# A four-phase decoder kernel: batches written out, weight loads placed later, router matmuls spread over units

## The edit

`over_batches` no longer uses a loop: every batch is written out, with constants where registers stood. The weight loads lent by the last batch of an attention phase, all issued in slot 0 before, go to slots 5, 8 and 15 (f0) and to slots 5, 7 and 15 (f1); the shift rows of that batch are moved in slots 4, 14 and 24. In f1 the 24 matmuls of the router, before all behind unit 9, are issued six at a time behind units 7 to 10; the turns of x go from units 6 and 7 to 5 and 6, the router's vector work from unit 9 to 10, the turn of its weights from unit 13 to 14.

```diff
--- before.py
+++ after.py
@@ -231,15 +231,8 @@
 
 
 def over_batches(eng, body, peeled=0):
-
-
-    body(0, 0, False, True)
-    with eng.Fori(0, (B - 2 - peeled) // 2) as it:
-        for p in range(2):
-            body(it * 2 + (1 + p), (1 + p) % 2, True, True)
-    for n in range(B - 1 - peeled, B - 1):
-        body(n, n % 2, True, True)
-    body(B - 1, (B - 1) % 2, True, False)
+    for n in range(B):
+        body(n, n % 2, n > 0, n + 1 < B)
 
 
 SLOTS = NG * GROUP_UNITS
@@ -1244,13 +1237,16 @@
     banks.close()
 
 
-    def load_first(sp):
+    def load_set(sp, s):
         sp.wait_ge(before.signals["read"], before.signals["read_count"])
-        for s in range(SETS):
-            cols = slice(s * SET, (s + 1) * SET)
-            sp.dma_start(raw[0][:, :, cols], load_weight_rows(w_gate[:, cols])).then_inc(w_in[s], 16)
-            sp.dma_start(raw[1][:, :, cols], load_weight_rows(w_up[:, cols])).then_inc(w_in[s], 16)
+        cols = slice(s * SET, (s + 1) * SET)
+        sp.dma_start(raw[0][:, :, cols], load_weight_rows(w_gate[:, cols])).then_inc(w_in[s], 16)
+        sp.dma_start(raw[1][:, :, cols], load_weight_rows(w_up[:, cols])).then_inc(w_in[s], 16)
+
+    def load_first_x(sp):
         sp.dma_start(x_in[:], batch_rows(x_dram, 0)).then_inc(x_loaded, 16)
+
+    def load_down(sp):
         sp.dma_start(raw_down[:], w_down.rearrange("(s p j) n -> p s j n", s=SETS, j=FOUR)).then_inc(down_in, 16)
 
     def split_piece(s, piece):
@@ -1503,7 +1499,8 @@
         for what in last_steps():
             step(B, (B - 1) % 2, what)
 
-    early = {("sync", 0): [load_first]}
+    early = {("sync", 5): [lambda sp: load_set(sp, 0)], ("sync", 8): [lambda sp: load_set(sp, 1)],
+             ("sync", 15): [load_first_x, load_down]}
     for i in range((SETS + 1) * FOUR):
         s, piece = divmod(i, FOUR)
         early["gpsimd", 5 * (2 + i // 3) + i % 3] = [lambda pool, s=s, piece=piece: split_high(pool, s, piece)]
@@ -1536,7 +1533,7 @@
     RING = 3
     LAG = 2
 
-    TURN_AT, LOGITS_AT, COMB_AT = 6, 9, 13
+    TURN_AT, LOGITS_AT, COMB_AT = 5, 7, 14
     SUM_AT, STATS_AT, SCALE_AT = LAG - 1, LAG, LAG + 1
     ROUTE_STEPS = 7
     PAIRS = E // 2
@@ -1654,8 +1651,6 @@
         sp.wait_ge(before.signals["read"], before.signals["read_count"])
         sp.dma_start(router_in[:], w_router).then_inc(router_loaded, 16)
         sp.dma_start(x_in[:], batch_rows(x_dram, 0)).then_inc(x_loaded, 16)
-        for i in range(RAW):
-            load_weights(sp, i)
 
     def comb_first(sp):
         store_comb(sp, 0, 0)
@@ -1756,7 +1751,7 @@
                 if has_next:
                     if TURN_AT <= i < TURN_AT + HC:
                         scalar_turn_x(act, n + 1, 1 - par, i - TURN_AT)
-                    if i == LOGITS_AT:
+                    if i == LOGITS_AT + TT - 1:
                         scalar_logits(act, n + 1)
                     if i == COMB_AT:
                         scalar_turn_comb(act, n + 1, 1 - par)
@@ -1874,16 +1869,17 @@
             last = nc.tensor.transpose(misc[:, t * P:(t + 1) * P], x_in[:, t, c * P:(c + 1) * P], k.ident[:])
         last.then_inc(xT_psum, 1)
 
-    def tensor_logits(pe, m, par):
+    def tensor_logits(pe, m, par, tiles=range(TT)):
         pe.wait_ge(xT_lo, (m + 1) * HC)
-        for t in range(TT):
+        for t in tiles:
             tokens = slice(t * P, (t + 1) * P)
             for a, b in ((0, 0), (1, 0), (0, 1)):
                 for c in range(HC):
                     last = nc.tensor.matmul(misc[:, t * E:(t + 1) * E], xT[a][par][:, c, tokens], router[b][:, c, :],
                                             start=t == 0 and a == b and c == 0, stop=b == 1 and c == HC - 1,
                                             skip_group_check=True)
-        last.then_inc(logits_psum, 1)
+        if t == TT - 1:
+            last.then_inc(logits_psum, 1)
 
     def tensor_turn_comb(pe, m):
         pe.wait_ge(route_step, (m + 1) * ROUTE_STEPS)
@@ -1930,8 +1926,8 @@
                 if has_next:
                     if TURN_AT <= i < TURN_AT + HC:
                         tensor_turn_x(pe, n + 1, 1 - par, i - TURN_AT)
-                    if i == LOGITS_AT:
-                        tensor_logits(pe, n + 1, 1 - par)
+                    if LOGITS_AT <= i < LOGITS_AT + TT:
+                        tensor_logits(pe, n + 1, 1 - par, (i - LOGITS_AT,))
                     if i == COMB_AT:
                         tensor_turn_comb(pe, n + 1)
 
@@ -1955,7 +1951,8 @@
         nc.vector.tensor_tensor(router[1][:], misc[:, 0:HC * E].rearrange("p (c e) -> p c e", e=E),
                                 router[0][:].bitcast(F32), ALU.subtract).then_inc(router_lo, 1)
 
-    early = {("sync", 0): [load_first], ("sync", 38): [comb_first],
+    early = {("sync", 5): [load_first], ("sync", 7): [lambda sp: load_weights(sp, 0)],
+             ("sync", 15): [lambda sp: load_weights(sp, 1)], ("sync", 38): [comb_first],
              ("gpsimd", 15): [lambda pool: pool_split_weights(pool, 0)],
              ("vector", 22): [lambda dve: vector_split_weights(dve, 0)],
              ("gpsimd", 20): [lambda pool: pool_split_weights(pool, 1)],
```

## The computation

```python
x = _layernorm(x + _L0_attn_ref(x, W_qkv, b_qkv, W_dense, b_dense))  # 16 heads of 16, causal softmax
x = _layernorm(x + _L0_ffn_ref(x, w_gate, w_up, w_down))   # silu(x@g)*(x@u), the 2 largest |h| of each 4 kept, @down
x = _layernorm(x + _L1_attn_ref(x, Wq, Wk, Wv, Wo))        # 16 query heads, 4 key/value heads, causal softmax
x = _layernorm(x + _L1_ffn_ref(x, gate_w, Wg, Wu, Wd, sWg, sWu, sWd))
# the last one, per token:
#   w = sigmoid(x @ gate_w.T); the 8 largest of 16 kept, divided by their sum, times 2.5
#   out = (silu(x@sWg) * (x@sWu)) @ sWd  +  sum over e of w[e] * ((silu(x@Wg[e]) * (x@Wu[e])) @ Wd[e])
```

## Baseline

| what | value |
|---|---|
| time, median of 3 runs | 1854.1 us (1845.92 to 1856.95) |
| the profiled execution | 1850.93 us, span 1849.2 us |
| PE (TensorE matmul) busy | 1733.0 us, 94% of the span |
| DVE / ACT / POOL busy | 63% / 48% / 30% |
| chain that ended last | PE 73%, DVE 10%, issue 5%, ACT 4%, DMA 3% |
| instructions | 34128 |

### One profiled run, no edit

The page is one execution under the profiler, slowest core; times in us unless marked ns, Lnnn a source line. Parts: engine busy times, 40 slices in busy tenths (PEclk is TensorE's granted clock), DMA queues, the critical chain, the costliest instruction groups (busy, mean ns, idle before and its releaser), DMA issues.

```text
span 1849.2 us, 34128 instructions
## 1 busy us (share of the span) xinstructions
PE 1733.0 (94%) x11314; PEld 1312.1 (71%) x11314; DVE 1156.4 (63%) x3577; ACT 882.6 (48%) x1556; POOL 549.6 (30%) x698
## 2 busy tenths in 40 slices
PE   5999999987999999689989999889999999999997
PEld 3566566654788878556656665578888888888886
DVE  4788788875677777778878887255333434333332
ACT  1566666663444343256656666343433333333332
POOL 2123233344233342412222223123232323323232
PEclk8799999997999999789999999789999999999999
DMA  4334333340111221322333322342131112123110
GB/s 121 82 94 106 92 97 97 85 140 24 46 36 34 68 66 35 87 76 77 91 86 88 88 77 71 114 137 76 69 116 70 70 59 69 60 69 115 59 69 12
DMA packets 106222, 144.46 MB, mean 78 GB/s; under 512 B 10969, under 2 KB 74409, under 8 KB 106025
## 3 DMA queue, kind: packets, MB, share of 16 engines
q1 hardware_dynamic: 106056, 142.37, 26.4%
HBM read 79.32 MB, written 17.04 MB: 52 GB/s over the span
## 4 chain that ended last, share of the span: by engine, by line
PE 73%; DVE 10%; issue 5%; ACT 4%; DMA 3%; SPq 2%; POOL 2%; DVEq 0%; ACTq 0%; POOLq 0%
PE f_out L1908 11%; PE f_gate L1897 10%; PE f_up L1897 10%; PE a_t L1009 9%; PE a_work L923 9%; PE a_o L1026 8%; PE a_s L997 3%; PE f_out L1491 3%; SPq L555 2%; DVE a_masked L844 2%; PE a_misc L1045 2%; PE f_gate L1458 2%; PE f_up L1458 2%; PE a_misc L1038 1%; PE f_misc L1883 1%
## 5 line engine op out<-in xcount | busy, mean ns | idle before, releaser
L844 DVE CUSTOM_DVE_ANT_0 a_masked<-a_s,key_mask 128x512 bf16<-128x512 f32 (+3 forms) x1024 | 453.5, 486 | 109.1 <-PE a_s L997 101.4
L743 ACT ACTIVATE a_probs<-a_t 128x512 f32<-128x512 f32 x640 | 359.3, 594 | 209.3 <-PE a_t L1009 205.5
L644 POOL TENSOR_SCALAR_AFFINE_SELECT a_probs<-a_probs 128x256 f32<-128x256 f32 (+1 forms) x384 | 174.3, 486 | 594.3 <-ACT a_probs L743 594.3
L997 PE MATMUL a_s<-a_k_stack,a_q_stack 64*128 64x512 f32 (+3 forms) x1024 | 307.2, 383 | 19.9 <-DMA a_k_stack<-a_pk_hi 10.1
L1703 POOL TENSOR_TENSOR f_hT_lo<-f_hidden,f_hT_hi 128x512 fp32r<-128x512 f32 x144 | 185.5, 1288 | 443.0 <-ACT f_hT_hi L1753 443.0
L1009 PE MATMUL a_t<-a_q_stack,a_k_stack 64*128 64x512 f32 (+3 forms) x1024 | 280.7, 368 | 15.1 <-issue 5.3
L1009 PEld LDWEIGHTS a_t<-a_q_stack,a_k_stack 64*128 64x128 f32 x1024 | 161.7, 192 | 173.1 <-ACT a_probs L743 89.2
L1840 DVE TENSOR_TENSOR f_silu<-f_silu,f_comb_rows 128x512 f32<-128x512 f32 x128 | 93.8, 733 | 243.2 <-ACT f_silu L1750 243.1
L1753 ACT ACTIVATE f_hT_hi<-f_hidden 128x512 fp32r<-128x512 f32 x144 | 91.1, 633 | 254.8 <-DVE f_hidden L1847 252.0
L1026 PE MATMUL a_o<-a_probs,a_v_ones 128*32 128x512 f32 (+3 forms) x2048 | 188.0, 465 | 12.4 <-POOL a_probs L644 12.4
L997 PEld LDWEIGHTS a_s<-a_k_stack,a_q_stack 64*128 64x128 f32 x1024 | 169.3, 196 | 39.9 <-DVE a_row_max L844 22.9
(11 more groups left out here) (195 smaller groups left out, 3452.6 us busy)
## 6 DMA issues: line engine op xcount, KB each, us to landing
f_comb_rows<-comb_rows SPq DMA_DIRECT2D x64, 512.0 KB, 5.4
a_q_stack<-a_pk_hi SPq DMA_DIRECT2D x128, 128.0 KB, 2.7
a_q_stack<-a_pk_lo SPq DMA_DIRECT2D x64, 128.0 KB, 2.7
a_k_stack<-a_pk_hi SPq DMA_DIRECT2D x64, 128.0 KB, 2.7
stream<-a_normed SPq DMA_DIRECT2D x16, 512.0 KB, 2.9
f_x_in<-stream SPq DMA_DIRECT2D x16, 512.0 KB, 4.8
f_x_res<-stream SPq DMA_DIRECT2D x16, 512.0 KB, 3.9
a_x_in<-_attn_hidden_states_dram SPq DMA_DIRECT2D x8, 512.0 KB, 4.0
```

The lines of the kernel that those rows point to most:

```text
L644: return nc.gpsimd.affine_select(out=blocks, in_=blocks, compare_op=ALU.is_ge, fill=0.0, base=0, pattern=[[0, count], [1, P]], channel_mul ...
L743: nc.scalar.activation(probs[g % 2][:, pair, unit, :], t_bank[u % 2][:], ACT.Exp, scale=SCALE).then_inc(exp_done, 1)
L844: last = nc.vector.tensor_tensor_reduce(masked[u % 2][:, col:col + keys], s_bank[u % 2][:, col:col + keys], k.key_mask[:, S - keys:], 1.0, ...
L997: last = nc.tensor.matmul(s_bank[u % 2][:, col:col + keys], q[:, qt * P:(qt + 1) * P], key[:, 0:keys], start=i == 0, stop=True, skip_group ...
```

## Measured

New time over old: 0.9866, so faster.

The kernel after takes 1825.46 us (median of 4 runs, 1822.99 to 1828.39) against 1851.28 us (4 runs, 1845.92 to 1856.95). The ratio of the times is 0.9866, with a 95% interval of 0.9831 to 0.9900: 25 us (1.3%) faster. The profiled execution took 1822.99 us, with a span of 1821.3 us; 27.9 us less than the span of before.

A forecast was written before the change was run, and what follows sets the result against it. TensorE, busy for 94% of the span, was taken to bound the kernel. Terms of 3.4 + 7.2 + 2 + 6 + 4, or 22.6 us of 1854.1, gave 1832 us, 1821 to 1847 us at 8 in 10.

The forecast's parts named there:

- The jumps of a0 and a1: Middle batches of a0 and a1: the batch where the loop jumps back runs long; written out, 3.4 + 7.2 us go.
- The jumps of f1: Expert phase: a stretch with a jump took 80.24 us against 79.26; two jumps give 2 us.
- The router: Expert phase: clock falls after 24 narrow matmuls, four stretches, about 1.5 us each; six at a time between wide products saves 6 us.
- The loads: a0's last batch: PE waits 3.3 us for a shift row behind about 3 MB of loads; issuing them later saves about 4 us.
- The strongest way to the other side: Larger programs starve engines of instructions, later loads push GpSimd's casts into a0's masks: 1875 us; slower by over 1%: 0.04.

## Review

### Why the prediction was right

The forecast was 1832 us (1821 to 1847), 22.6 us less; measured were 1825.5 us, about 25 less. The main cause is that the loops' jumps are gone: where an engine's program jumped back to the start of its loop, that engine stood still for up to 5.3 us. With the loops alone written out the kernel took 1837.0 us, ratio 0.9928 (0.9893 to 0.9963), or 13.3 us less.

- **The jumps of a0 and a1, forecast 3.4 + 7.2 us from one long batch in each.** The traces gave 3.3 and 7.9. With only TensorE's program looping, a0 lost nothing and a1 lost 6.0 us in one execution and 0.0 in another. With only VectorE's looping, a0 lost 5.1 and a1 2.4. So a0's hole was VectorE's and reached TensorE through the row maxima. In a1 the kernel before lost 7.2 us to a hole of TensorE's own; in executions without that hole, kernels with the same loops lost 2.3 and 3.6 us there, after VectorE had stood for 2.7 us. The step that failed is that the prediction took a jump's price for a constant: 7.2 us was the price in one profiled execution, and a hole as large is not always there to be removed.
- **What a jump waits for.** In the two executions in which TensorE stood for 4.5 and 5.3 us at a1's jump, three packets of 16 KB came in one after another on the large instruction queue (q8), from just ahead of the hole to its end. In the second execution of one of these two programs there was no hole, and that queue had one packet in the same 60 us instead of six. With all programs written out it had four there, 90 in all, and every middle batch of a0 took an even 48.0 us and of a1 45.6. The Trainium skill, page "Runtime: NRT & Kernel Launch", section "Instruction fetch mechanics", says that a taken branch whose target is outside the fetched window forces a DMA fetch before execution goes on, while sequential fetching is mostly hidden. The traces agree: packets come in beside the hole, and the straight kernel's packets cost nothing that shows. That the fetch is what TensorE waits for rests on their coming at the same time.
- **The jumps of f1, forecast 2 us.** They are TensorE's: 1.3 to 2.0 us each with only its program looping, nothing with only VectorE's. In the kernel before, the first cost 0.98 us and TensorE idled 0.99 us at the second; with the router spread but the loops left, they cost 2.6 and 2.4 us in the one execution profiled. Why they cost more there is open.
- **The router, forecast 6 us.** With the 24 narrow matmuls in one block the clock fell in 4 of 7 batches before, 1.6 us each, and in 11 of 21 over three kernels. Spread, it fell in none of 35 batches in five profiled executions, and the spread itself cost nothing: 79.26 us as in an undisturbed stretch. Alone it brought only 3.5 us (ratio 0.9981, 0.9964 to 0.9998), so this term was too large for the change by itself; in the profiled execution f1's jumps took 2.8 us of it back. On top of the other two parts, where there is no jump, f1's middle batches went from 478.7 (loops alone written out) to 475.6 us. The Trainium skill, page "TensorE: Matmul & The Clock Gate", section "What's actually happening", has a monitor of TensorE's activity set the clock between two levels. The trace agrees on the two levels; but the clock fell with TensorE shown as busy throughout the stretch (80.85 of 80.85 us), behind matmuls of 16 columns, so busy time alone doesn't tell when it falls.
- **The loads, forecast 4 us.** The shift row, 4 KB, landed 7.9 us after issue behind 3.5 MB of weights and x (the forecast had about 3 MB). With the loads issued behind it TensorE no longer waits for it, and the batch went from 47.6 us (loops alone written out) to 43.4. A part came back: TensorE waited six times for GpSimd's masks, 9.2 us in all, instead of three times, 5.8 us. So a0's end gained 3.3 us with the loads alone moved and 4.0 with all three. The timing of that part alone, ratio 0.9977 (0.9950 to 1.0004), can't show it; the traces do, as that stretch took 139.4 to 140.7 us in five with the loads later and 143.1 to 146.9 in three without.
- **The strongest way to the other side**, instructions running short in longer programs and the casts in the way of the masks, 1875 us: the first was not seen at all; the second is the added waits for the masks just told.

That the total came so close is in part luck. At a0's, a1's and f1's jumps, three profiled executions with all loops lost 13.4, 11.1 and 9.3 us, of which the forecast's 12.6 was read from the dearest. And of the 27.9 us between the two profiled executions about 4, the router's first block left out, lie in stretches for which the sum had no term, 1.9 of them at the start, where nothing was changed.

The three parts alone sum to 13.3 + 3.5 + 4.3 = 21 us, and together they bring 25. The intervals are wide enough to cover that. That the spread router pays more once the jumps are gone would fit too, but rests on one profiled execution. What decides whether TensorE's jump in a1 needs a fetch stays open; the program doesn't fix it, as two executions of the same one differed.

### What to carry to other kernels

Look for one batch that is longer than its twins: in a loop, the difference can be the price of the jump. An engine that idles there with nothing to wait for is the one to suspect; put the loop back, or take it out, on that engine alone to find out. If there are few turns and the straight copies at the ends keep pace, write the loop out. Read the price from several executions, as one may show a hole that others lack. Put a small transfer that TensorE waits for ahead of megabytes on the same queue, not behind; and scatter narrow matmuls between wide ones, even where TensorE never shows as idle.

### What the runs showed of the hardware

- The price of one jump is not a constant. TensorE's in a1 was 0.0 or 6.0 us in two executions of the same program; in f1 a jump cost 1.0 us in one program and 2.6 in another; VectorE's in a0 3.4 or 5.1 us.
- Times scatter less with the loops written out, as far as so few runs tell: the standard deviation is 5.7 us over 22 runs of the kernel before, 2.5 over 7 with the loops alone written out and 2.8 over 4 of the kernel after. The two other kernels with loops have 3.6 us (router spread) and 5.0 us (loads later) over 10 runs each.
- A hole of TensorE can cost more than its idle time, as the clock falls behind it: a1's batch with 5.3 us of idle TensorE had a mean clock of 0.94 of full speed (it moves between 2.4 and 1.2 GHz) and was 7.2 us longer; the one with 4.5 us had 0.93 and was 6.0 us longer. The same short wait does not always end alike: TensorE waited 1.5 us for VectorE's row maxima in a1 in two kernels, in one the clock stayed at 1.00 and the batch was 2.3 us longer, in the other it was 0.97 and 3.6 us.
